# Layer 0 of a two-layer transformer: ternary sums and signs placed later, key moves spread over two issuers, projections planned in halves

### What does this kernel compute?

```python
def ternary_quant(w):
    s = jnp.mean(jnp.abs(w))
    q = jnp.clip(jnp.round(w / s), -1.0, 1.0) * s
    return w + jax.lax.stop_gradient(q - w)

def _L0_attn_ref(x, wq, wk, wv, wo):          # x (2, 1024, 256), H = 16, HD = 16
    q = (x @ wq.T).reshape(b, s, H, HD).transpose(0, 2, 1, 3)   # k, v alike
    scores = jnp.einsum('bhqd,bhkd->bhqk', q, k) / np.sqrt(HD)
    prob = jax.nn.softmax(jnp.where(causal, scores, -jnp.inf), axis=-1)
    out = jnp.einsum('bhqk,bhkd->bhqd', prob, v)
    return out.transpose(0, 2, 1, 3).reshape(b, s, d) @ wo.T

x = x + _L0_attn_ref(_layernorm(x), wq, wk, wv, wo)
x = x + _L0_ffn_ref(_layernorm(x), w1, w3, w2)   # weights through ternary_quant
x = x + _L1_attn_ref(_layernorm(x), Wq, Wk, Wv, Wo, bo)
x = x + _L1_ffn_ref(_layernorm(x), U, V, W1, b1, W2, b2)
```

### What was edited?

The loads of the three ternary weights move from the head of the queue to after the maxima of unit 1. Their sums of magnitudes and scales move from between the projections into units 3, 4 and 5, and with them the signs on GpSimd. The K moves of the second half of the first quad, and the K moves of the second quad, are issued by GpSimd instead of ScalarE and SyncE. The order of the moves left on SyncE changes a little. A query or key projection is planned in two halves (one contraction chunk each), between which other work can stand; the low-part splits on VectorE get places of their own in the plan; maxima of unit 0 are preferred to projections that could start less than 500 ns sooner; filler is now planned only before the first mix.

```diff
--- before.py
+++ after.py
@@ -147,24 +147,25 @@
     return last
 
 
-def merge(units, maxes, couples, groups, group_of, projections):
+def merge(units, maxes, couples, groups, group_of, projections, whole):
 
 
     PE_COLUMN, MIX_COLUMN, DVE_COLUMN, ACT_COLUMN = 0.62, 1.75, 1.07, 0.75
-    HOP, MAX_LAG, BUSY = 200.0, 4300.0, 280.0
+    HOP, MAX_LAG, BUSY, PATIENCE = 200.0, 4300.0, 280.0, 500.0
     order = []
     pe, dve, act = 0.0, 0.0, 0.0
     slot_free, exp_end, mix_end = [0.0, 0.0], [], []
     bank_free, reader, taken = [0.0] * 7, [None] * 7, {}
     evacuated, neg_at, max_at, out_at, out_done = [], {}, {}, {}, {}
     next_max, next_couple, next_mix, next_project, items = [0, 0], 0, 0, 0, 0
+    half, splits, summed = 0, [], []
     turns, outs = [], []
     tail = [("pair", j) for j in range(4)]
     scales = [("scale", n) for n in range(3)]
     to_project, what_slot = [], {}
     last_unit = len(units) - 1
     group_last = {last: g for g, (_, _, _, last) in enumerate(groups)}
-    loaded = lambda u: (12500.0, 20000.0, 37000.0, 37000.0, 55000.0)[u] if u < 5 else 0.0
+    loaded = lambda u: (13500.0, 23500.0, 36000.0, 36000.0, 55000.0)[u] if u < 5 else 0.0
     scores_cost = lambda per, width, masked: per * (width * PE_COLUMN + 60.0 + (90.0 if masked else 0.0))
 
     def pick(choice):
@@ -190,18 +191,34 @@
     def ready_tail(entry):
         return out_done.get(last_unit - 1 + entry[1] // 2)
 
+    def split_next():
+
+        nonlocal dve
+        ready, n = splits.pop(0)
+        order.append(("split", n))
+        dve = max(dve, ready) + 690.0
+        evacuated[n] = dve + HOP
+
     while True:
         choices = []
+        u, i = next_max
+        while splits and splits[0][0] <= pe:
+            split_next()
         if next_project < projections:
+            while splits and splits[0][1] <= next_project - 4:
+                split_next()
             start = max(pe, evacuated[next_project - 4] if next_project >= 4 else 0.0)
-            choices.append((start, 3, "project", None))
+            choices.append((start + PATIENCE * (u == 0 and pe > loaded(0)), 3, "project", None))
         at = slot_free[items % 2]
         now = max(pe, at)
-        u, i = next_max
         pending = [(max(now, neg_at[t]), 0, ("turn", t)) for t in turns] + [(max(now, out_at[o]), 1, ("out", o)) for o in outs]
-        if scales:
-            pending.append((max(now, 12000.0), 0, scales[0]))
-        elif 0 in turns:
+        if scales and u == 3 + scales[0][1] and not summed:
+            summed.append(scales[0])
+            order.append(("sum", scales[0][1]))
+            dve = max(dve, pe) + 1750.0
+        if summed and i >= 4:
+            pending.append((now, 0, summed[0]))
+        if 0 in turns:
             pass
         elif u <= last_unit:
             pending.append((max(now, loaded(u)), 2, ("max", u, i)))
@@ -229,17 +246,25 @@
         if not choices:
             return order, taken
         start, _, kind, what = min(choices, key=lambda c: (c[0], c[1]))
-        if next_project == projections and (next_couple == 0 or next_mix == len(groups)) and start - pe > BUSY + HOP:
+        if next_mix == 0 and next_project == projections and start - pe > BUSY + HOP:
+            while splits:
+                split_next()
             order.append(("busy", int((start - pe - HOP) / BUSY)))
         if kind == "project":
-            order.append(("project", next_project))
-            if next_project in (0, 3):
-                order += [("sum", n) for n in ((0, 1) if next_project == 0 else (2,))]
-            pe = start + 1860.0
-            act = max(act, pe + HOP) + 600.0
-            evacuated.append(act + 900.0)
-            next_project += 1
+            start -= PATIENCE * (u == 0 and pe > loaded(0))
+            order.append(("project", next_project, half))
+            pe = start + (1860.0 if whole(next_project) else 930.0)
+            if half or whole(next_project):
+                act = max(act, pe + HOP) + 600.0
+                evacuated.append(act + HOP)
+                if not whole(next_project):
+                    splits.append((act + HOP, next_project))
+                next_project, half = next_project + 1, 0
+            else:
+                half = 1
         elif kind == "couple":
+            while splits:
+                split_next()
             cu, kb, pair, per, q0 = couples[what]
             order.append(("couple", what))
             banks = pick(score_banks())[1]
@@ -298,6 +323,7 @@
                 pe = start + 100.0
                 dve = max(dve, pe + HOP) + 700.0
                 scales.remove(what)
+                summed.clear()
             else:
                 pe = start + 600.0
                 act = max(act, pe + HOP) + 600.0
@@ -370,6 +396,8 @@
              "sign_steps", "signs_done"))
         moved_of = lambda quad, half: moved[half if quad == 0 else quad + 1]
         MOVES = 16 * QUAD * 6
+        pool_moved = [sem(f"pool_moved{n}") for n in range(2)]
+        pool_moves = {(0, 1): 0, (1, 0): 1, (1, 1): 1}
 
 
         def max_parts(half):
@@ -412,7 +440,7 @@
         value_nth = {n: i + 1 for i, n in enumerate(value_items)}
         part_nth = {PROJECTIONS[n][1:]: split_nth[n] for n in split_items}
 
-        ORDER, BANKS = merge(UNITS, MAXES, COUPLES, GROUPS, group_of, NP)
+        ORDER, BANKS = merge(UNITS, MAXES, COUPLES, GROUPS, group_of, NP, lambda n: n in value_items)
         ITEMS = [entry[1:] for entry in ORDER if entry[0] == "item"]
         number = {item: n for n, item in enumerate(ITEMS)}
         banks_of = lambda *what: BANKS[what][0]
@@ -428,14 +456,13 @@
         NORM_BANKS = [psum[:, 0:2, :], psum[:, 2:4, :]]
         LAST_NORM = psum[:, 4:6, :]
         WARM = 40
-        SPREAD = {0: [(0, 0, (0, 1))], 1: [(0, 0, (2, 3))], 2: [(0, 1, range(QUAD))], 3: [(1, 0, (0,))], 4: [(1, 0, (1,))],
-                  5: [(1, 0, (2,))], 6: [(1, 0, (3,))], 7: [(1, 1, (0, 1))], 8: [(1, 1, (2, 3))]}
+        SPREAD = {0: [(0, 0, (0, 1))], 1: [(0, 0, (2, 3))], 2: [(0, 1, range(QUAD))]}
         LAST = NU - 1
         half_rows = lambda par, n: slice(TILE * par, TILE * par + n)
         own_cols = lambda half: slice(512 * half, 512 * half + 512)
 
         with nc.Block() as block:
-            def move(issuer, quad, halves, which, part, heads=range(QUAD)):
+            def move(issuer, quad, halves, which, part, heads=range(QUAD), moved_to=None):
 
                 nth = max(part_nth[quad, half] for half in halves)
                 issuer.wait_ge((high_done, low_done)[part], nth)
@@ -450,7 +477,7 @@
                             dst, of = k3[to, pair, cols], src
                         else:
                             dst, of = q3[to, halves[0]:halves[-1] + 1, pair, :], src.rearrange("d (a n) -> d a n", n=512)
-                        issuer.dma_start(dst.bitcast(FP32), of).then_inc(moved_of(quad, halves[0]), 16)
+                        issuer.dma_start(dst.bitcast(FP32), of).then_inc(moved_to or moved_of(quad, halves[0]), 16)
 
             def put_max(issuer, u, parities=range(2)):
 
@@ -476,8 +503,6 @@
                     at = TILE * par + MAX_ROW
                     sp.dma_start(k3[at:at + 2, :, :].rearrange("r h (s n) -> r (h s) n", n=P).bitcast(FP32),
                                  ones[0:2, :].unsqueeze(1).broadcast_to([2, PAIRS * SEQ // P, P])).then_inc(ones_in, 16)
-                for n in range(3):
-                    sp.dma_start(raw[n][:, :], ternary[n][0].rearrange("p a b -> p (a b)")).then_inc(raw_in[n], 16)
                 for half in range(HALVES):
                     for part in range(2):
                         move(sp, 0, (half,), Q, part)
@@ -487,11 +512,13 @@
                     for part in range(2):
                         move(sp, quad, (0, 1), which, part)
 
+                put_max(sp, 0, (1,))
                 move_quad(1, Q)
-                put_max(sp, 0, (1,))
-                move_quad(1, K)
                 for u in range(1, NU):
                     put_max(sp, u)
+                    if u == 1:
+                        for n in range(3):
+                            sp.dma_start(raw[n][:, :], ternary[n][0].rearrange("p a b -> p (a b)")).then_inc(raw_in[n], 16)
                     if u < 5:
                         move_quad(2 + (u - 1) // 2, (Q, K)[(u - 1) % 2])
 
@@ -507,6 +534,10 @@
                                (mask_k[:, :, :], stage[1].rearrange("p (a n) -> p a n", a=2)), (eye[:, :], stage[2])):
                     nc.gpsimd.tensor_copy(to, of).then_inc(tables_made, 1)
 
+                for part in range(2):
+                    move(pool, 0, (1,), K, part, moved_to=pool_moved[0])
+                for part in range(2):
+                    move(pool, 1, (0, 1), K, part, moved_to=pool_moved[1])
                 for n, (_, signs) in enumerate(ternary):
 
                     pool.wait_ge(scaled, 3 * n + 3)
@@ -558,8 +589,8 @@
                     dve.wait_ge(recip_done, u + 1)
```

(36 more changed lines are left out.)

### Where does the old version spend its time?

The page is one execution under the profiler, slowest core; times in us unless marked ns, Lnnn a source line. Parts: engine busy times, 40 slices in busy tenths (PEclk is TensorE's granted clock), DMA queues, the critical chain, the costliest instruction groups (busy, mean ns, idle before and its releaser), DMA issues. The chain is left out here.

```text
span 413.9 us, 7146 instructions; the slowest of 8 cores (407.9 to 413.9 us)
## 1 busy us (share of the span) xinstructions
PE 378.8 (92%) x2642; PEld 237.7 (57%) x2642; DVE 290.7 (70%) x495; ACT 217.2 (52%) x369; POOL 130.3 (31%) x112
## 2 busy tenths in 40 slices
PE   8989899899999999899899899399899999999986
PEld 8754444444544544446688677366466565565575
DVE  3535866747788788114757688539999999997863
ACT  1321232355676677885366647276465465678421
POOL 0008995000000000000167003137564564587300
PEclk9996855558999999999999999799999999999999
DMA  6745230340143000000490046604543944631010
GB/s 202 247 109 120 40 64 2 63 80 16 26 75 58 5 2 2 4 2 2 137 352 23 0 108 153 170 17 107 126 103 89 250 100 103 160 89 38 25 52 25
DMA packets 21741, 34.62 MB, mean 84 GB/s; under 512 B 5128, under 2 KB 12296, under 8 KB 21580
## 3 DMA queue, kind: packets, MB, share of 16 engines
q1 hardware_dynamic: 20908, 33.38, 31.7%
q10 hardware_dynamic: 800, 0.80, 0.8%
HBM read 14.96 MB, written 0.72 MB: 38 GB/s over the span
## 5 line engine op out<-in xcount | busy, mean ns | idle before, releaser
L639 ACT ACTIVATE a_probs<-psum 128x512 f32<-128x512 f32 (+2 forms) x160 | 78.9, 561 | 52.7 <-PE psum L706 29.5
L533 DVE TENSOR_REDUCE a_part_max<-psum 128x2 f32<-128x1024 f32 (+2 forms) x80 | 86.5, 1115 | 23.7 <-PE psum L706 11.8
L1320 ACT ACTIVATE arena<-psum 128x896 f32<-128x896 f32 (+4 forms) x48 | 38.9, 811 | 47.8 <-PE psum L1589 47.2
L1286 POOL TENSOR_TENSOR arena<-arena,keep_sb 128x128 f32<-128x128 f32 x64 | 51.2, 818 | 30.3 <-ACT arena L1342 30.3
L1410 DVE TENSOR_TENSOR arena<-arena 128x896 f32<-128x896 f32 (+6 forms) x52 | 48.2, 927 | 3.5 <-PE psum L1610 1.2
L698 PE MATMUL psum<-a_q,a_k 50*128 50x512 f32 (+3 forms) x192 | 43.4, 467 | 4.8 <-ACT a_probs L639 3.0
L795 PE MATMUL psum<-a_probs,a_values 128*17 128x512 f32 (+3 forms) x384 | 45.6, 553 | 1.0 <-ACT a_out_sb L651 1.0
L698 PE MATMUL psum<-a_k,a_q 48*128 48x512 f32 (+3 forms) x192 | 44.6, 490 | 1.9 <-DVEq L552 0.8
L1962 POOL CAST keys_hh<-arena 112x1024 fp32r<-112x1024 f32 x1 | 1.0, 1038 | 137.7 <-DMA arena<-key_aux 137.7
L1588 PE MATMUL psum<-queries,keys_hh 128*128 128x512 f32 (+4 forms) x96 | 37.0, 390 | 7.1 <-DMA queries<-a_q_low 6.3
L698 PEld LDWEIGHTS psum<-a_q,a_k 50*128 50x128 f32 x192 | 20.9, 206 | 38.9 <-ACT a_probs L639 35.7
(11 more groups left out here) (191 smaller groups left out, 676.5 us busy)
## 6 DMA issues: line engine op xcount, KB each, us to landing
keys_hh<-a_k_high SPq DMA_DIRECT2D x26, 128.0 KB, 2.4
queries<-a_q_high SPq DMA_DIRECT2D x26, 128.0 KB, 2.3
a_raw<-w SPq DMA_DIRECT2D x3, 768.0 KB, 10.1
arena<-wq SPq DMA_DIRECT2D x1, 2048.0 KB, 13.2
a_wo<-wo SPq DMA_DIRECT2D x8, 256.0 KB, 2.8
queries<-a_q_low SPq DMA_DIRECT2D x13, 128.0 KB, 2.4
keys_la<-a_k_low SPq DMA_DIRECT2D x12, 128.0 KB, 2.4
rows<-x SPq DMA_DIRECT2D x4, 256.0 KB, 6.4
```

What stands on the lines that cost most here:

```text
L533: nc.vector.reduce_max(part_max[:, u % 2, s, :, pair:pair + per, qb], scores, AXIS.X).then_inc(free, 1)
L639: nc.scalar.activation(to[:, pair:pair + per, par, :], score_bank(c, par, per * (512 - q0)).rearrange("k (b n) -> k b n", b=per), ACT.Exp, ...
L1286: nc.gpsimd.tensor_tensor(part, part, keep[:, :].unsqueeze(1).broadcast_to([P, REP, OB]), ALU.mult).then_inc(masks_done, 1)
L1320: nc.scalar.activation(to, scores, ACT.Tanh, scale=1.0 / (30.0 * HD1 ** 0.5)).then_inc(tanhs_done, 1)
```

### How long did it take before?

| | us |
|---|---|
| median of 3 runs | 414.26 (414.11 to 416.49) |
| the profiled execution's own time | 415.74 |
| its span on the slowest core (core 0) | 413.9 |
| spans of all cores | 407.9 to 413.9 |
| PE busy, whole span | 378.8 (92%) |
| DVE, ACT, POOL busy | 290.7, 217.2, 130.3 |
| granted TensorE clock, core 0 | 0.926 |

### What did the forecast say?

TensorE was taken to bound the stretch before unit 0's first scores. 414.3 - 5.5 (idle and filler won) + 1 (late sums) = 409.8 us, less 0.8 us for the clock: 409.0 us, range 402.5 to 414.5.

### Faster or slower?

Slower: a run takes 3.0% more time than it did.

The changed kernel takes 427.55 us (median) beside 415.38 us for the kernel before: a ratio of 1.030, with a 95% interval of 1.019 to 1.042. It is slower; I had forecast 409.0 us. Each median holds one execution in a slower state (439.88 and 442.77 us), which the ratio leaves out.

What follows compares the result with a forecast made beforehand.

Steps and rivals of the forecast that it cites:

- the sooner start: Before unit 0's first scores: 5.5 us of 6.35 us of TensorE idle time and filler would be won.
- the idle 2.66 us: Before unit 0's first scores: TensorE's wait for the third scale, behind a sum queued on VectorE, would go.
- most of the filler: Before unit 0's first scores: ten filler matmuls of 0.84, 1.22 and 0.79 us would mostly go, projections filling the time.
- the start is won in full: Whole kernel: the 5.5 us won before unit 0's first scores was subtracted whole from 414.3 us.
- the late sums: Units 3 to 5: three sums of 1.74 us on VectorE and three scales would cost TensorE 1 us.
- the plan beyond the start stays as it was: Units 3 to 5: sums and scales were charged as added load, 1 us; no term for a changed order.
- 0.8 us of gain: Stretch before unit 0's scores: fewer gaps may let some run at full clock, 0.8 us gained on average.
- the strongest way to a slower kernel: Unit 1's maxima wait for GpSimd's slow moves, sums delay units 3 to 5, clock stays low: 417 us; slower by over 1% 0.12.

### Why was the prediction wrong?

**The main cause.** The change makes the kernel slower, 427.6 us beside 415.4, because TensorE's granted clock falls to one half twice more in layer 0's attention: near 105 us (104 to 112 us) on seven of the eight cores and near 145 us (139 to 151 us) on all eight. It falls because the late ternary work makes `merge` plan another order, in which three and four maxima, not one, stand between the last couple of units 2 and 4 and the first couple of the next unit. Three measurements show it. With nothing but the old order of maxima, couples and mixes put back, late sums, scales, loads and signs all kept, the kernel took 414.2 us beside 415.4 us before and 427.6 us for the change. With the ternary work put back to its early place it took 414.7 us. And with 54 filler matmuls added to the changed kernel between the last mix of units 0, 2 and 4 and the first couple of the next unit, 17.1 us of added work, it became faster, 423.0 us, and the fall near 105 us was gone on all cores, that near 145 us on six. The runs show that the order brings the falls and that work put into these stretches takes most of them away. Which part of the stretches counts (the maxima, the missing couples, or the short waits) no run separates.

Some words for what follows. A copy-out is ScalarE's copy of a unit's mixed values out of PSUM; it marks the unit's end. Half-clock time is 2 x (1 - granted clock) x length. The fixed part is what a line through the spans and half-clock times of all cores gives where the half-clock time is nothing.

**How the trace shows such a fall.** The timeline of PE in the changed kernel, core 4, around the copy-out of unit 4:

```profile
146.23 0.41 PE L832 MATMUL psum<-a_probs,a_values 128*17 128x128 f32 x8
146.57 0.38 PE L731 MATMUL psum<-a_k,a_q 48*128 48x256 f32 x2
146.80 0.23 PE L739 MATMUL psum<-a_eye,a_mask_q 64*128 64x64 bf16 x4
...
147.40 0.23 PE L739 MATMUL psum<-a_eye,a_mask_q 64*128 64x64 bf16 x4
148.62 0.65 PE L780 MATMUL psum<-ident,a_out_sb 128*128 128x128 f32 x4 [0.99 <-DVE a_part_max L564]
149.58 0.44 PE L731 MATMUL psum<-a_k,a_q 48*128 48x384 f32 x2 [0.30 <-DVE a_part_max L564]
...
151.24 0.80 PE L731 MATMUL psum<-a_k,a_q 48*128 48x512 f32 x2
```

From 146.57 us to the next couple at 150.82 us there is no mix and no couple, only maxima 256 to 512 wide and mask matmuls, a turn of 4 blocks, and 1.29 us of waiting for VectorE to take the maxima. A maximum 512 wide takes 0.50 us up to 150.11 us and 0.80 us from 151.24 us on: the clock has halved. In the kernel before, core 0, the same maxima stand between couples and mixes:

```profile
142.38 0.50 PE L698 MATMUL psum<-a_q,a_k 50*128 50x512 f32 x2
142.71 0.39 PE L698 MATMUL psum<-a_k,a_q 48*128 48x512 f32 x2
...
143.72 0.50 PE L698 MATMUL psum<-a_q,a_k 50*128 50x512 f32 x2
144.14 0.41 PE L795 MATMUL psum<-a_probs,a_values 128*17 128x128 f32 x8
144.55 0.50 PE L698 MATMUL psum<-a_k,a_q 48*128 48x512 f32 x2
144.99 0.51 PE L698 MATMUL psum<-a_q,a_k 50*128 50x512 f32 x2
```

Couples of 0.50 us stand between the maxima, TensorE does not wait for VectorE, and the granted clock is 1.00 all through. The first of the two falls in the changed kernel, core 4, comes the same way, after the last couple of unit 2 (at 105.41 us):

```profile
105.41 0.31 PE L731 MATMUL psum<-a_q,a_k 50*128 50x128 f32 x2
...
106.82 0.44 PE L731 MATMUL psum<-a_k,a_q 48*128 48x384 f32 x2
...
107.75 0.45 PE L731 MATMUL psum<-a_k,a_q 48*128 48x384 f32 x2
...
108.53 0.38 PE L784 MATMUL psum<-a_sums,a_ones 128*128 128x1 f32 x2 [0.25 <-DVE a_part_max L564]
108.84 0.50 PE L731 MATMUL psum<-a_q,a_k 50*128 50x512 f32 x2
109.39 0.66 PE L780 MATMUL psum<-ident,a_out_sb 128*128 128x128 f32 x4
110.18 0.80 PE L731 MATMUL psum<-a_q,a_k 50*128 50x512 f32 x2
```

A couple 512 wide takes 0.50 us at 108.84 us and 0.80 us at 110.18 us. The longest wait since 105.41 us was 0.25 us.

**What a fall costs.** One program gave both cases. Cores 3, 4, 6 and 7 of the changed kernel fell between 104 and 110 us and ran 23.8 us at half clock between the copy-outs of units 1 and 3; that stretch took 39.7 us. Core 0 did not fall there, and took 30.9 us. The stretch costs 8.8 us more for 23.8 us of half clock, 0.37 us for each. Over whole spans the same price comes out, 0.35 us. Slowest core against slowest core, 89 us at half clock less 57 us, times 0.35, is 11 us; the fixed part is 2 us higher, 393.9 beside 391.9 us. Together that is 13 us, where the spans differ by 12 us (424.9 beside 413.1 us on average). So most of the loss is clock. The 2 us are a sum of larger terms: with 0.36 us taken off for each us of half clock, the means over the cores win 4.3 us up to the copy-out of unit 0, and lose 2.3 us up to that of unit 1, 1.2 us up to that of unit 3 and 2.8 us up to that of unit 5.

The Trainium skill, "TensorE: Matmul & The Clock Gate", part 1 (the HAM clock gate), says that a monitor of recent TensorE activity switches the clock between 1.2 and 2.4 GHz. The trace agrees: cut into windows of 1 us, the changed kernel's core 4 runs at 0.50 or 1.00 from 50 to 200 us, except where the clock changes, and its two falls stand behind stretches like that from 146.57 to 150.82 us. The Trainium skill, "Trainium Kernel Development and Optimization", section Performance Expectations, warns that matmul busy time is a bad measure of how near a kernel is to its roofline. The trace agrees here too: TensorE is busy 92% before and 91% after, and from 100 to 175 us, slowest core beside slowest core, even 0.9 us more (71.3 beside 70.4), while it gets through 188 fewer matmuls.

**Right: the sooner start, but for a part that I did not count there.** I said that the idle 2.66 us and most of the filler before unit 0's first couple would go, and counted 5.5 us. The first couple came 8.5 us sooner, at 44.70 us beside 53.22 us (slowest core of either kernel). TensorE's idle time and filler ahead of it fell by only 4.1 us, from 8.6 to 4.5 us, as a new wait of 1.46 us came. The rest is clock: before, this core ran 11.7 us at half clock ahead of the first couple, after the change none; at 0.36 that is 4.2 us.

**Wrong: that the start is won in full.** At equal half-clock time it did not show at the end of the kernel. The fixed part of the span is 391.8 us with the ternary work early again, 392.2 us with the old order and late sums, and 391.9 us before. What was won up to unit 0's copy-out (6.6 us on average with the ternary work early) was for the most part handed back up to unit 1's (4.1 us; why is not shown), and part of the win was half-clock time and not idle time. That filler mattered so little is an argument from these sums. With the ternary work early the plan holds no filler at all, and the kernel took 414.7 us; but no run took filler out by itself.

**Wrong, and mis-sized: the late sums.** I charged 1 us for three sums and three scales in units 3 to 5. With the old order and a clock of 1.00, unit 1 to unit 3 took 32.4 us, not 29.9: 2.5 us for the late work that falls there, two sums and two scales with GpSimd's signs beside them. But the sums as work were not the trouble. With each cut from 1.74 us to 0.16 us the kernel still took 426.8 us, and where the clock stayed up unit 1 to unit 3 took 30.9 us, the same as on the changed kernel's core 0 with the sums whole.

**Wrong: that the plan beyond the start stays as it was.** This is the step that failed. I treated the ternary work as load put on top of an unchanged order. In fact the plan is one greedy pass, in which each item takes the next of two PSUM slots and each cost shifts all later choices. The three scales and sums reordered the plan from the couples of unit 1 to those of unit 5. The order was in the diff's reach, and I did not ask which neighbours each maximum would get. The measured cost of the step is the two falls: 16.6 and 11.9 us at half clock on the mean core between the copy-outs of units 1 and 5, where the kernel before has 0.4 us; at 0.36 that is 10 us, which the sum had at nothing.

**Wrong in sign: the clock.** I added 0.8 us of gain because fewer gaps should keep the clock up. Up to unit 1's copy-out this held: half-clock time fell from 42.6 to 37.8 us on the mean core. Behind it the clock fell, for 28 us at half clock, where I had taken 1.00 from the rows of before as given. As the strongest way to a slower kernel I named late keys from GpSimd, with 417 us. GpSimd was not late: it issued 24 moves in 11.7 us and was done at 37.6 us, and no wait for them stands among TensorE's waits in layer 0's attention. I had named a low clock only as the companion of such a wait.

### What carries over to other kernels?

Where a clock of 1.00 stands in the rows of a stretch, ask which work stands in it: here couples and mixes stood between the maxima, and a plan that bunched the maxima lost 3%, though cutting the added sums gave none of it back. When a change inserts small work into a greedily planned order, compare the two orders item by item where they diverge, before costing the work that was moved. On several cores the slowest one sets the time, so a stretch in which the clock may or may not fall costs more than its average price: the changed kernel's mean core took 419.6 us and its slowest 424.9 us.

### What did the runs show of the hardware?

A fall needs no long idle gap: near 148 us the longest wait was 0.99 us, in a window (132 to 150 us) of which the profile calls TensorE busy for 16.4 us of 18. How long the clock stays down differs from core to core of one program (3, 17 or 24 us between the copy-outs of units 1 and 3), though TensorE is called busy all the while (21.5 of 22 us from 110 to 132 us on core 4). Half-clock times of the cores of one execution differ, and so their spans lie 12 us apart (415.4 to 427.1 us). In the lines through the cores' spans of all six kernels an added microsecond at half clock cost 0.34 to 0.38 us. VectorE and ScalarE did not slow with TensorE: on core 4 of the changed kernel one exponential of 512 columns took 605 ns from 100 to 110 us, at full clock, and 594 ns from 110 to 132 us, at half clock, and a maximum over 1,024 columns 1,220 and 1,224 ns.

GpSimd's issue of a move was cheap here. This is its timeline in the changed kernel, core 4; the first 8 moves took 0.51 us each:

```profile
25.56 4.08 POOL L480 DMA_DIRECT2D a_k<-a_kh  x8 [13.54 <-ACT a_kh L658]
29.62 1.91 POOL L480 DMA_DIRECT2D a_k<-a_kl  x4
31.90 3.81 POOL L480 DMA_DIRECT2D a_k<-a_kh  x8 [0.37 <-ACT a_kh L658]
35.71 1.91 POOL L480 DMA_DIRECT2D a_k<-a_kl  x4
```
